# Reordering the M and G products of an audio tower's prologue and its filler products

**Profile.** The page is one execution under the profiler, slowest core; times in us unless marked ns, Lnnn a source line. Parts: engine busy times, 40 slices in busy tenths (PEclk is TensorE's granted clock), DMA queues, the critical chain, the costliest instruction groups (busy, mean ns, idle before and its releaser), DMA issues.

```text
span 310.6 us, 6886 instructions; the slowest of 8 cores (306.2 to 310.6 us)
## 1 busy us (share of the span) xinstructions
PE 291.5 (94%) x2543; PEld 260.5 (84%) x2543; DVE 258.4 (83%) x595; ACT 220.4 (71%) x447; POOL 185.8 (60%) x231
## 2 busy tenths in 40 slices
PE   7889999998999999999998999999999999899990
PEld 3678568797998988999997889899899988699990
DVE  3657864799899999999899999989999863578875
ACT  2557575768797887888778778787787877937440
POOL 7481000677567777856577766667575544257895
PEclk9999597897999999999999999999999999999997
DMA  7732000000000000000000000000000000000002
GB/s 172 245 79 58 1 0 2 0 3 0 2 0 2 2 2 2 0 2 0 2 0 3 2 1 2 1 2 0 3 2 0 3 0 2 0 3 0 2 9 56
DMA packets 6517, 5.19 MB, mean 17 GB/s; under 512 B 4589, under 2 KB 5973, under 8 KB 6485
## 3 DMA queue, kind: packets, MB, share of 16 engines
q1 hardware_dynamic: 5753, 4.19, 5.5%
q10 hardware_dynamic: 732, 0.58, 0.7%
HBM read 3.24 MB, written 0.51 MB: 12 GB/s over the span
## 4 chain that ended last, share of the span: by engine, by line
PE 61%; DVE 18%; issue 8%; POOL 5%; ACT 3%; DMA 3%; ACTq 0%; DVEq 0%; SPq 0%; POOLq 0%
PE ps L1066 26%; PE ps L988 7%; PE ps L1081 6%; DVE fx L1789 6%; DVE Fh L1798 4%; PE ps L1096 4%; PE ps L1163 3%; POOL Fl L1592 3%; DVE nmax L1888 2%; DMA kconv<-in_kconv 2%; PE ps L1019 2%; PE ps L1013 1%; PE ps L985 1%; PE ps L1044 1%; PE ps L1202 1%
## 5 line engine op out<-in xcount | busy, mean ns | idle before, releaser
L1592 POOL TENSOR_TENSOR Fl<-fx,Fh 128x496 fp32r<-128x496 f32 x79 | 100.6, 1278 | 72.8 <-DVE Fh L1798 61.4
L1066 PE MATMUL ps<-fkh,Fh 128*124 128x248 f32 x384 | 71.5, 295 | 0.3 <-DVE Fh L1798 0.3
L1789 DVE SCALAR_TENSOR_TENSOR fx<-fg,mix,ps 128x496 f32<-128x496 f32 x96 | 68.8, 721 | 1.1 <-ACT ps L1308 0.9
L1066 PE MATMUL ps<-fkh,Fl 128*124 128x248 f32 x384 | 65.8, 280 | 2.2 <-POOL Fl L1592 2.2
L1308 ACT ACTIVATE ps<-fq,mix 128x496 f32<-128x496 f32 x96 | 65.6, 685 | 1.2 <-DVE fx L1789 1.1
L1066 PE MATMUL ps<-fkl,Fh 128*124 128x248 f32 x384 | 65.0, 278 | 0.0
L1372 ACT ACTIVATE prob<-ps,nmax 124x248 f32<-124x248 f32 x128 | 52.9, 467 | 13.0 <-DVE nmax L1888 12.8
L1066 PEld LDWEIGHTS ps<-fkh,Fh 128*124 128x124 f32 x384 | 54.2, 187 | 2.6 <-DVE Fh L1798 1.0
L1066 PEld LDWEIGHTS ps<-fkh,Fl 128*124 128x124 f32 x384 | 53.3, 186 | 3.4 <-POOL Fl L1592 3.4
L1798 DVE CAST Fh<-fx 128x496 fp32r<-128x496 f32 x90 | 54.7, 608 | 0.0
L1381 ACT COPY probT<-ps 124x496 f32<-124x496 f32 x62 | 35.6, 574 | 25.2 <-PE ps L1081 24.7
(11 more groups left out here) (271 smaller groups left out, 514.2 us busy)
## 6 DMA issues: line engine op xcount, KB each, us to landing
xt<-in_x SPq DMA_DIRECT2D x3, 224.0 KB, 5.7
late<-in_late SPq DMA_DIRECT2D x1, 644.0 KB, 10.2
oT<-in_wall SPq DMA_DIRECT2D x1, 520.0 KB, 10.7
zs<-zh SPq DMA_DIRECT2D x8, 62.0 KB, 2.1
zs<-zl SPq DMA_DIRECT2D x8, 62.0 KB, 2.2
out_dram<-h_all SPq DMA_DIRECT2D x4, 112.0 KB
wf<-in_wf SPq DMA_DIRECT2D x1, 416.0 KB, 9.1
weights<-in_weights SPq DMA_DIRECT2D x1, 256.0 KB, 7.1
```

The source lines that it names most:

```text
L1066: mm = pe.matmul(dst, F_[:, u % 2, o, ft, b * N + t * NT:b * N + (t + 1) * NT], k_[:, par, ft, b * N:(b + 1) * N], start=n == 0, stop=n == ...
L1592: gp.tensor_tensor(Fl[:, u % 2, o, ft, :], fx[:, k % 4], Fh[:, u % 2, o, ft, :].bitcast(F32), ALU.subtract).then_inc(lo_ready[True], 1)
L1789: nv.scalar_tensor_tensor(out=fx[:, k % 4], in0=fg[:, (par + shift) % 2, ft, :], scalar=mix[:, 1, ft, head:head + 1], in1=part(n), op0=ALU ...
```

**Old kernel.**

| | us |
|---|---|
| median of 3 runs (range) | 311.62 (311.42 to 312.48) |
| profiled execution, its own time | 312.43 |
| its span on the slowest core, core 5 | 310.6 |
| spans of the 8 cores | 306.2 to 310.6 |
| granted TensorE clock, mean of a core, lowest to highest | 0.960 to 0.983 |
| busy on core 5: TensorE, VectorE, ScalarE, GpSimd | 291.5, 258.4, 220.4, 185.8 |

**Computes.**

```python
h = tok(x)                                   # sign(x) conv sign(kernel), batch norm
q, k, v = (layernorm(h) @ w_qkv.T + b_qkv)   # 8 heads of 8 channels
qgr, kgr = qr(q).Q, qr(k).Q
attn_grass = (qgr @ kgr.T) ** 2 * grassman_scale
dots = q @ k.T
a = concat([dots * scale, dots ** 2 * riem_scale, attn_grass])   # 24 maps
a = softmax(conv_w @ batchnorm(a) + conv_b)  # 24 maps to 8 heads
h = h + (a @ v) @ w_proj.T + b_proj
h = h + experts(layernorm(h))                # argmax gate, one of 8 experts
```

**Patch.** TensorE's prologue: the eight fills ahead of the wide M products are gone, with the two waits in front of them; the second and third G product come directly behind the first, and the compact M products behind all three; of the eleven fills while the first tiles are mixed, two are left. ScalarE copies the compact M out behind the first high part instead of ahead of the fifth scaling. VectorE takes the row maximum of the very first slot ahead of the last high part of that slot instead of behind it.

```diff
--- before.py
+++ after.py
@@ -1221,23 +1221,18 @@
                         y_bias = cst["y_bias"][0:Y_LOW + 1]
                         rest(R_Y, ((128, 0, cst["w1"], w1h[:]), (Y_LOW + 1, HID, y_bias[:, 0:Y_FIRST], y_parts[:, 0:Y_FIRST])))
                         rest(R_Y + 1, ((Y_LOW + 1, 0, y_bias[:, Y_FIRST:], y_parts[:, Y_FIRST:]),))
-                        pe.wait_ge(b_step, SIGNS_BEGUN + 4 * (D - 1))
-                        keep_busy(4, FILL_BANK)
-                        pe.wait_ge(b_step, SIGNED)
-                        keep_busy(4, FILL_BANK)
                         pe.wait_ge(rest_free, RESTS_TAKEN[R_WALL + 2])
                         m_products(M_BANK, 2 * H, ident[0:BH, 0:2 * H], wide_ready)
                         keep_busy(2, FILL_BANK)
                         product(T_G1)
+                        product(T_G2)
+                        product(T_G3)
                         pe.wait_ge(rest_free, RESTS_TAKEN[-1])
                         m_products(COMPACT_BANK, B, bmask[0:BH, 0:B], m_ready)
-                        product(T_G2)
-                        product(T_G3)
-                        pe.wait_ge(side_free, PROLOGUE.index(T_G2) + 1)
-                        keep_busy(5, FILL_BANK)
-                        for n in range(FT):
-                            pe.wait_ge(mixed_ready, n + 1)
-                            keep_busy(2, FILL_BANK)
+                        pe.wait_ge(mixed_ready, 1)
+                        keep_busy(1, FILL_BANK)
+                        pe.wait_ge(mixed_ready, 2)
+                        keep_busy(1, FILL_BANK)
                         difference(0)
 
                     def epilogue():
@@ -1499,13 +1494,15 @@
                         feature(PROLOGUE.index(T_G1), T_G1, 0, 0)
                         act.wait_ge(side_free, PROLOGUE.index(T_G1) + 1)
                         scaled(0, 3, 0)
-                        act.wait_ge(m_ready, 1)
-                        nc.scalar.copy(mch[:].rearrange("p b j -> p j b"),
-                                       ps[:, COMPACT_BANK, 0:12 * B].rearrange("p (j b) -> p j b", b=B)).then_inc(mch_ready, 1)
                         act.wait_ge(piece_ready, PIECES_OF[T_G3])
                         scaled(0, 4, 0)
                         for n in range(TILES):
                             high(n)
+                            if n == 0:
+                                act.wait_ge(m_ready, 1)
+                                nc.scalar.copy(mch[:].rearrange("p b j -> p j b"),
+                                               ps[:, COMPACT_BANK, 0:12 * B].rearrange("p (j b) -> p j b", b=B)
+                                               ).then_inc(mch_ready, 1)
                             if n >= 3:
                                 scaled(0, n + 2, 0)
 
@@ -1894,7 +1891,12 @@
                         step(p, tile_at(s, two[0]), par)
                         slot_task(p, par, s, first, last, feature, finish)
                         if len(two) == 2:
-                            step(p, tile_at(s, two[1]), par)
+                            if S:
+                                step(p, tile_at(s, two[1]), par)
+                            else:
+                                mixed(p, tile_at(s, two[1]), par)
+                                row_max(S)
+                                high(p, tile_at(s, two[1]) - 1, par)
                         if s == FEATURES + 1 and not last:
                             dve.wait_ge(tile2_ready[T_K1], p + 2)
                             split_k(p + 1, 1 - par, 0, 2)
@@ -1905,7 +1907,8 @@
                             variance(p - 1)
                         if last and s == NS - 1:
                             split_z2(0)
-                        row_max(S)
+                        if S:
+                            row_max(S)
                         if last and s == 12:
                             inverse_deviation(1, slice(0, 4 * (NP - 1)))
 
```

**Effect.** Faster: a run takes 0.81% less time than it did.

The kernel takes 309.41 us (median of 8 runs, 308.40 to 310.93) against 312.12 us (311.11 to 312.48) before. The ratio is 0.9919, with a 95% interval of 0.9898 to 0.9939: 0.8% faster, clear of noise. In the profiled execution the slowest core is now core 1.

What follows compares the result with a forecast made beforehand. The prediction took a chain crossing engines, not TensorE's throughput, to set the span around the change. Its terms, -1.1 - 2.2 + 0.3 + 0.3 = -2.7 us, gave 308.9 us, between 307.2 and 311.0.

Steps and rivals of the forecast that it cites:

- The eight fills ahead of M save 1.1 of their 1.8 us: TensorE's prologue: without the fills the first G product starts near 48.2 instead of 49.27 us, a gain of 1.1 us.
- The compact M leaves the chain, 2.2 us: Prologue: second and third G product follow the first at once, so the first mix starts 2.2 us sooner.
- Fewer fills stand against the gain, through the clock: Mixing of the first tiles: nine fills fewer probably leave TensorE at half clock when scores begin; charged 0.3 us.
- 0.3 us for ScalarE's compact copy: ScalarE's prologue: the compact copy now stands between the first two high copies, on the path; charged 0.3 us.
- 0.3 us for the clock in the scores: First scores: nine products take 1.86 us at lower clock against 1.09 at full; most hides, charged 0.3 us.
- The row maximum is worth nothing: First slot on VectorE: the earlier row maximum only trades places with a cast on a busy engine; 0 us.
- The half clock might last through eight groups of scores: Scores, strongest opposing case: 0.77 us per group, 6.2 us, kernel ends near 314.8 us; chance of slower 0.09.

**Why the prediction of -2.7 us came true, and which of its steps did not hold.**

**The main cause.** The kernel went from 312.12 to 309.41 us (ratio 0.9919, 0.9898 to 0.9939). The whole of it lies in one stage of the prologue, from ScalarE's first scaling to the second low part that VectorE copies out of PSUM after a TensorE difference: 16.93 us before and 14.49 us after on a core whose granted clock is 0.50 in the middle of it ("at half clock" below). Two paths run side by side through this stage, and the change shortened both. One goes through TensorE alone: first G product, the rest of the products, fills, the difference of the third tile. The other goes from the G products over VectorE's first three mixes to the same difference. On a core at half clock TensorE's path from the first G product to the difference lasted 0.70 + 2.66 + 2.00 + 3.65 = 9.01 us before (G, compact M, G, eleven fills) and 2.89 + 2.66 + 1.12 = 6.67 us after (all G, compact M, two fills). The largest single term of the gain is the nine fills, 3.65 - 1.12 = 2.53 us; the difference, which then ran at half clock, took 1.0 us of it back. The shorter second path was needed as well: with the compact M products alone put back ahead of the second and third G product, nearly all of the gain was lost (0.9985, 0.9961 to 1.0009). The balance of the stage, core 0 before against core 1 after:

| term | us |
|---|---|
| first G product sooner after ScalarE's first scaling (3.61 to 2.49) | -1.1 |
| nine fills fewer (3.65 to 1.12) | -2.5 |
| G products at half clock (0.70 + 2.00 to 2.89) | +0.2 |
| difference at half clock (0.83 + 0.24 to 1.65 + 0.43) | +1.0 |
| sum, against 16.93 - 14.49 = 2.44 measured | -2.4 |

From the first low part, which the difference of the third tile gives, to the second it is 3.21 us in both. The lines of TensorE's path before the change, in the chain of core 0 (start us, us, what):

```profile
47.41 0.70 PE ps L1019 x4
48.11 2.66 PE ps L1202 x48
50.77 2.00 PE ps L1019 x8
52.77 3.65 PE ps L1143 x11
56.43 0.83 PE ps L1152 x2
57.26 0.24 PE ps L1154
...
57.52 0.04 DVE Fl L1805
```

In core 5, the slowest, the same path stands in the timeline, and its first low part begins as long after the first G product (59.39 - 49.27 = 10.12 us) as in core 0 (57.52 - 47.41 = 10.11 us):

```profile
54.10 4.19 PE L1143 MATMUL ps<-zs,whi 128*128 128x496 f32 x11
...
59.39 0.68 DVE L1805 CAST Fl<-ps 128x496 fp32r<-128x496 f32 x1 [0.92 <-PE ps L1154]
```

**Step by step.**

- *The eight fills ahead of M save 1.1 of their 1.8 us, since ScalarE's three scalings hold the two copies that the first G product needs.* Right. Counted from the first scaling the product began 3.60 or 3.61 us later before and, on seven of eight cores, 2.49 or 2.50 us after; ScalarE ran the three scalings for 1.87 us and the two copies directly behind them. On these seven cores VectorE's first piece of M began 0.76 to 1.15 us after the first scaling, and the product came at the same distance all the same. With the eight fills put back alone the distance was 3.60 or 3.61 us again on seven of eight cores.
- *The compact M leaves the chain, 2.2 us.* Right for the first mix: from the first G product it came after 3.64 instead of 5.66 us on the slowest cores, 2.0 us sooner. Wrong as a statement on the chain: before the change the products stood on both paths, and they left only the one over the mixes. On TensorE's path to the difference they stayed, with 2.66 us. Issued twice, they added 2.55 to 3.04 us on cores whose G products ran at half clock. Put back ahead of the second and third G product, they cost most of the gain (ratio to the kernel before 0.9985, 0.9961 to 1.0009, against 0.9919).
- *Fewer fills stand against the gain, through the clock.* The step that failed. With eleven fills put back alone the kernel was no faster than before (1.0019, 0.9993 to 1.0046). Leaving out nine fills did cost something through the clock (1.0 us in the difference), but the prediction put what it saves at nothing, and that is the largest term: 2.5 us, because at half clock the fills stood between the compact M and the difference. The prediction read the chain of the slowest core only, which goes over the mixes; the path over the fills ended within 0.1 us of it there, and in core 0 of the same execution the eleven fills stand in the chain with 3.65 us.
- *0.3 us for ScalarE's compact copy and 0.3 us for the clock in the scores.* The size fits, the place does not: between first mix and second low part 0.7 us were lost (7.67 to 8.36 us on the slowest cores), and they were lost on TensorE's path, in the compact M and the fills at half clock and in the difference, which took 1.65 + 0.43 instead of 0.83 + 0.24 us. The compact copy itself (0.34 us) stands in this stage in the chain of none of the eight cores.
- *The row maximum is worth nothing.* As far as the rows show, right: with it put back the distance from the second low part to the multiplication for the second query feature was 4.15 to 4.18 us, after the change 4.15 to 4.20.
- *The half clock might last through eight groups of scores.* It did not: the clock rose between 56 and 58 us in the slowest core, as the scores began, and from the second low part to the end the slowest core took 247.9 us, before 248.0. On one of the eight cores the first nine score products did run at half clock, for 1.86 us, and there it was 3.81 instead of 3.21 us from the first low part to the second.

The total came out close (312.12 - 309.41 = 2.71 us between the medians, 2.44 us in the stage, against 2.7 forecast), and that was partly luck, since two errors met: 2.2 us were booked for the compact M, which stayed on TensorE's path, and nothing for nine fills, which left it with 2.5 us (1.5 us after what the difference lost).

**The clock.** In seven of the eight profiled executions of this study the slowest core ran the last of its G products at half clock. Products of 248 columns stood 0.21 us apart at a granted clock of 0.50 (48.68, 48.89 and 49.10 us in core 1 after) and 0.11 us apart at 1.00 (core 4). The Trainium skill, page "TensorE: Matmul & The Clock Gate", section "Wait — 56ns, not 53.3ns?", gives columns divided by 1.2 GHz as the distance of matmuls at the lower rate; for 248 columns that is 0.207 us, an estimate from the page with which the trace agrees.

**What to carry to other kernels.**

Where several engines meet at one point, follow the chain in more than one core: a filler, or a product that was "moved off the path", may be the last link in a core with another clock, and the kernel's time is that of the slowest core. In this kernel the fillers were free only where TensorE would otherwise have waited; at half clock the same eleven fills took 4.13 us instead of 2.69 us and turned from free into a cost of 2 us. Two parts of a change that shorten two parallel paths can be worth little one by one: undoing either of two parts here, the order of the products or the fewer fills, lost nearly all of the gain or all of it. And where a chain names an engine just ahead of a step, look in another core whether the step can begin before that engine is done.

**What the runs showed of the hardware that was not expected.**

The granted clock in one and the same piece of code differed between cores and executions. After the change two of eight cores ran the twelve G products at full clock; in the execution with eleven fills put back six of eight did, although the fills come only behind those products. In five executions whose code is the same up to these products it was two to six cores of eight. After the change the stage lasted 14.49 us on four of the five cores at half and 13.13 us on the two at full, whose clock fell to 0.50 behind the compact M products (52 to 54 us in core 4). The Trainium skill, page "TensorE: Matmul & The Clock Gate", section "What's actually happening", says that the number of a kernel's matmuls that run at the lower rate varies from run to run; these executions agree.

The clock reaches even the compact M products, which have only 8 columns: 48 of them took 1.50 us at full clock and 2.66 us at half.
